# A vision block on one core: first tokens of the shared expert parts moved ahead of the routing matmuls, with another order of output matmuls

## The chip, the core and the metric

The kernel runs on one core of a Trainium2 chip. The core has five engines, each with its own instruction queue that is worked off in order: TensorE (PE, matmuls into the eight banks of PSUM), VectorE (DVE), ScalarE (ACT), GpSimd (POOL) and SyncE (SP, which here only issues DMAs). They meet through semaphores. The metric is the device time of one execution in microseconds (us); the time of a kernel is the median of several executions.

## What is computed

A patch embedding, a layer norm with attention, and a layer norm with a mixture of experts, on 32 images of 16 tokens each (T = 512 tokens, width 256). The second half is what the change touches:

```python
h = h + attention(layernorm(h))            # 16 heads of 64, causal over the 16 tokens
x = layernorm(h)                           # 512 x 256
shared = silu(x @ shared_gate_w.T) * (x @ shared_up_w.T) @ shared_down_w.T     # inner width 256
w = softmax(x @ router_weight.T)           # 32 experts
top_idx = top_k(w + e_score_bias, 6)
top_w = take(w, top_idx) / sum(...)        # combine[t, e] holds these weights, 0 elsewhere
gate, up = split(einsum('th,eih->tei', x, gate_up_proj))                       # inner width 128
y = einsum('tei,ehi->teh', silu(gate) * up, down_proj)
h = h + einsum('teh,te->th', y, combine) + shared
```

## The kernel before

Tokens lie in four tiles of 128 (NT = 4, tile t). Each float32 operand of a matmul is split into a high part, rounded to the fast matmul type by ScalarE (`..._hi`), and a low part, the difference, made by GpSimd or VectorE (`..._lo`). A product is then three matmuls: high by high, and the two mixed ones.

Attention goes over eight groups of two heads (NG = 8). For each group TensorE makes queries, keys, scores and, once VectorE has turned the softmax, `values(g)`. ScalarE copies the result to `o_full` and `o_hi`; GpSimd makes `o_lo` for groups 0 to 5 in its own loop (lines 1159 to 1168: low half of the output weights of group g, `o_lo` of group g - 2, the softmax product of group g), VectorE makes it for groups 6 and 7. `output(g, tiles)` (from line 586) waits for `o_hi`, `o_lo` and the weights of the group and adds three matmuls for each tile into the tile's bank (U_BANK: 6, 7, 0, 1). When group 7 has been added to a tile, VectorE normalises it (`second_norm`, line 1412, in six parts for each tile, in an order that a list writes out): add the residual, statistics, summary, reciprocal of the root that ScalarE takes, `xn`, and for tiles 2 and 3 the low part of the transposed tile. TensorE turns each normalised tile (`transpose_tile`, line 495), ScalarE copies it to `xt_hi` (and, for tiles 0 and 1, to `xt_full`, from which GpSimd makes `xt_lo`, semaphore `xt_lo_first`). `keep_warm` issues matmuls on zeros whose results nobody reads; `add_residual(t)` puts h of tile t, turned, into the banks 4 and 5 where the result grows.

The mixture is worked off as items. Items 0 and 1 are the two halves of the shared expert (called parts 0 and 1 below), items 2 to 7 are the experts that come first by their bias (PEEL = 8 items). For an item `gate(j)` and `up(j)` are six matmuls each over all 512 tokens into a bank for even and a bank for odd items; `silu`, `h_make`, `h_high` and `h_low` make the inner activations, `down(j)` multiplies them into banks 4 and 5. Item weights are split by `gate_up_high` and `down_high` on ScalarE and `gate_up_low` and `down_low` on GpSimd; the buffers hold two items, so `gate_up_high(j)` waits for `up_mm` of item j - 2. `gate(j)` waits for the silu of item j - 2, whose bank it overwrites. SyncE loads an item's weights into one of four raw buffers once the two low halves of the item four before it are done (line 419).

The routing matmuls (line 687) need all four turned tiles. Behind them ScalarE copies the logits, TensorE turns them (line 767), VectorE subtracts the maximum, ScalarE takes the exponential, VectorE chooses six experts (`chosen`, line 1484). TensorE's matmuls with `chosen` (lines 781 and 785, "keys" below) give each token's place and each expert's count; then come the list of experts that are used (`place`, line 794), the turned weights (line 800) and `comb_t`, which SyncE stores to DRAM and reads back as broadcast rows (`load_row`, line 423). Each item from 4 on multiplies by such a row. Twelve further experts with few tokens go through a gathered path; its start on TensorE is `turn` (line 733, "the turns"), which needs the first row.

All this is one order written out by hand in each engine's queue. The order of TensorE from the end of attention to the routing matmuls in the kernel before: outputs of groups 0 to 2 on tiles 0 and 1, `values(5)`, group 3 on tiles 0 and 1, groups 0 to 3 on tiles 2 and 3, `values(6)`, groups 4 and 5 on all tiles, values of group 7 for tiles 0 and 1, groups 6 and 7 on tiles 0 and 1 with group 6 on tile 2, values of group 7 for tiles 2 and 3, the rest of the outputs, then residuals, transposes and warm matmuls in turns.

Of the kernel before, what the change touches and what calls it, by code (L numbers as in the profile page):

```python
# [51 lines left out]
def vit_block(nc, xp_d, w_tok_d, b_tok_d, wq_d, wk_d, wv_d, wu_d, bu_d, router_d, ebias_d, experts_d,  # L52
# [26 lines left out]
    with ExitStack() as ctx:  # L79
# [279 lines left out]
        def gate_bank(j):  # L359
            return banks[0 if j % 2 == 0 else 6]  # L360

        def up_bank(j):
            return banks[1 if j % 2 == 0 else 7]
# [3 lines left out]
        X2_BANK = [2, 3, 6, 7]  # L367
# [97 lines left out]
        def _(pe):  # L465
# [29 lines left out]
            def transpose_tile(nth, t, bank):  # L495
                pe.wait_ge(xn_ready, nth * NT + t + 1)
                for k in range(KD):
                    mm = pe.transpose(banks[bank][:, k * P:(k + 1) * P], xn[:, t, k * P:(k + 1) * P], ident)
# [137 lines left out]
            output(3, [0, 1])  # L636

            pe.wait_ge(sc_out, NG - 1)
            for g in range(4):
                output(g, [2, 3])  # L640
            values(NG - 2)
            output(NG - 4)
            output(NG - 3)
# [4 lines left out]
            output(NG - 2, [0, 1])  # L648
            output(NG - 2, [2])
# [4 lines left out]
            output(NG - 2, [3])  # L654
            keep_warm(1, 3)
            output(NG - 1, [2, 3])
            keep_warm(1, 3)
# [6 lines left out]

            add_residual(0)
            add_residual(1)
            keep_warm(1, 3)
            add_residual(2)
            transpose_tile(1, 0, X2_BANK[0])
            add_residual(3)  # L670
            transpose_tile(1, 1, X2_BANK[1])
            keep_warm(2, 0)
            transpose_tile(1, 2, X2_BANK[2])
            keep_warm(1, 0)
            transpose_tile(1, 3, X2_BANK[3])
            keep_warm(2, 0)
# [4 lines left out]
            pe.wait_ge(xt_hi_ok, 2 * NT)  # L681
            for i in range(3 * KD):
                p, k = i // KD, i % KD
                if i == 2 * KD:
                    pe.wait_ge(xt_lo_first, 2)
# [4 lines left out]

            def half_item(j, b, half, bank, done):
                for i in range(3 * KD):
                    k, p = i // 3, i % 3
                    at = k * 2 * P + half * P
                    ws = (ex_hi, ex_hi, ex_lo)[p][:, b % 2, at:at + P]
                    xs = (xt_hi, xt_lo, xt_hi)[p][:, k, :]
                    mm = pe.matmul(bank, ws, xs, start=(i == 0), stop=(i == 3 * KD - 1))  # L697
                mm.then_inc(done, 1)

            def gate(j, b):  # L700
# [4 lines left out]
                half_item(j, b, 0, gate_bank(b), gate_mm)  # L705

            def up(j, b):
                if not (type(j) is int and j < 2):
                    pe.wait_ge(hm_ok, j - 1)
                half_item(j, b, 1, up_bank(b), up_mm)  # L710
# [53 lines left out]
            gate(0, 0)  # L764
# [10 lines left out]
            up(0, 0)  # L775
            gate(1, 1)
            up(1, 1)
# [10 lines left out]
            gate(2, 2)  # L788
# [3 lines left out]
            up(2, 2)  # L792
# [9 lines left out]
            gate(3, 3)  # L802
# [86 lines left out]
        def _(act):  # L889
# [145 lines left out]
            root(1, 1)  # L1035
            root(1, 2)
            xt_high(1, 0, X2_BANK[0])
# [607 lines left out]
```

## Time and profile before

| | us |
|---|---|
| median of 3 runs | 156.31 (156.24 to 156.56) |
| the profiled execution | 156.96 |
| its span, first to last instruction | 155.1 |
| TensorE busy | 144.3 (93%) |
| VectorE busy | 98.8 (64%) |
| ScalarE busy | 77.0 (50%) |
| GpSimd busy | 55.8 (36%) |
| mean granted clock of TensorE | 0.994 of full speed |

Times in the rows are microseconds from the start of the span; L598 is line 598 of the kernel. Matmuls overlap each other, so the distance between two starts is the cost of one, and the time printed beside a matmul is longer. PEld is the loading of a matmul's stationary operand. A wait in brackets is idle time of the engine just before the instruction, with what ended it.

### The profile page before, as it was taken

The numbers are of one execution on the slowest core, as the hardware profiler recorded it, in microseconds if no ns is written. First come the engines' busy times: TensorE is split into PE (matmuls) and PEld (weight loads), VectorE is DVE, ScalarE is ACT, GpSimd is POOL, SyncE is SP. The second block draws the span as 40 slices with busy tenths as digits, with TensorE's granted clock in tenths as the row PEclk, the third lists the DMA queues.
The fourth block names the chain that finished last, engine by engine and source line by source line (L and its number), as shares of the span: only waits on it lengthen the run. The fifth ranks groups of instructions, "written<-read, shape, count | busy, mean of one in ns | idle before, by whom it ended". The sixth has DMA issues, their size and how long they took to land. (4 is left out here: it accounts for less than half of the span.)

```text
span 155.1 us, 2742 instructions
## 1 busy us (share of the span) xinstructions
PE 144.3 (93%) x941; PEld 110.5 (71%) x943; DVE 98.8 (64%) x249; ACT 77.0 (50%) x152; POOL 55.8 (36%) x57
## 2 busy tenths in 40 slices
PE   6999999979999999969879899999999999999990
PEld 1899587857788777759768796777646589758670
DVE  2493883791569999999996884586658623343600
ACT  4598439653434664575315544686445075314402
POOL 7000602993103644674360009335429205320200
PEclk9999999999999999999999999999999999999997
DMA  2999993840000000049980000410323720000003
GB/s 29 358 386 413 368 320 155 262 141 0 4 0 0 2 4 0 0 117 295 325 285 0 4 2 2 142 61 0 106 64 91 197 39 0 4 0 0 0 8 135
DMA packets 8146, 16.74 MB, mean 108 GB/s; under 512 B 1185, under 2 KB 3106, under 8 KB 8130
## 3 DMA queue, kind: packets, MB, share of 16 engines
q1 hardware_dynamic: 8130, 16.55, 32.6%
q8 instruction: 8, 0.13, 0.3%
q14 instruction: 8, 0.07, 0.1%
HBM read 15.95 MB, written 0.59 MB: 107 GB/s over the span
## 5 line engine op out<-in xcount | busy, mean ns | idle before, releaser
L1136 POOL TENSOR_TENSOR ex_lo<-xp,ex_hi 128x512 fp32r<-128x512 f32 (+1 forms) x16 | 17.5, 1108 | 27.1 <-ACT ex_hi L891 27.1
L1344 DVE SCALAR_TENSOR_TENSOR sc<-score_ps,consts 32x256 f32<-32x256 f32 (+1 forms) x36 | 13.7, 390 | 6.8 <-PE score_ps L562 6.3
L548 PE MATMUL bank<-xt_hi,wqk_hi 128*128 128x512 f32 x32 | 13.3, 415 | 1.0 <-DVE wqk_lo L1225 1.0
L548 PE MATMUL bank<-xt_hi,wqk_lo 128*128 128x512 f32 x32 | 12.5, 392 | 0.0
L548 PE MATMUL bank<-xt_lo,wqk_hi 128*128 128x512 f32 x32 | 12.5, 392 | 0.0
L1393 DVE STREAM_TRANSPOSE p_t<-pn 32x256 f32<-32x256 f32 x28 | 12.2, 434 | 0.3
L570 PE MATMUL bank<-p_t,v_sb 128*64 128x128 f32 x128 | 9.0, 280 | 3.2 <-DVE p_t L1393 3.0
L1167 POOL TENSOR_TENSOR pn<-pr,ri 128x256 f32<-128x256 f32 x7 | 4.3, 617 | 18.7 <-DVE ri L1385 18.7
L570 PEld LDWEIGHTS bank<-p_t,v_sb 128*64 128x64 f32 x128 | 6.8, 136 | 5.5 <-DVE p_t L1393 3.6
L891 ACT ACTIVATE ex_hi<-xp 128x512 fp32r<-128x512 f32 (+1 forms) x16 | 8.0, 520 | 3.8 <-PE bank L722 3.0
L1003 ACT ACTIVATE q_t<-bank 128x512 f32<-128x512 f32 x8 | 4.8, 599 | 9.7 <-PE bank L548 9.7
L562 PE MATMUL score_ps<-k_t,q_t 64*128 64x128 f32 x128 | 9.3, 285 | 0.0
L562 PEld LDWEIGHTS score_ps<-k_t,q_t 64*128 64x128 f32 x128 | 7.8, 187 | 1.9 <-issue 1.9
L1225 DVE TENSOR_TENSOR hm_lo<-stage,hm_hi 128x512 fp32r<-128x512 f32 x8 | 6.6, 825 | 4.0 <-ACT hm_hi L891 3.9
L1136 POOL TENSOR_TENSOR wu_lo<-stage,wu_hi 128x256 fp32r<-128x256 f32 x8 | 6.8, 853 | 5.7 <-ACT wu_hi L891 5.7
L1005 ACT ACTIVATE k_t<-bank 128x512 f32<-128x512 f32 x8 | 4.8, 598 | 7.2 <-PE bank L548 7.2
L548 PEld LDWEIGHTS bank<-xt_hi,wqk_hi 128*128 128x128 f32 x32 | 6.0, 187 | 3.2 <-issue 1.5
L1136 POOL TENSOR_TENSOR o_lo<-stage,o_hi 128x512 fp32r<-128x512 f32 x6 | 7.8, 1292 | 0.9 <-ACT o_hi L891 0.9
L891 ACT ACTIVATE hm_hi<-stage 128x512 fp32r<-128x512 f32 x8 | 5.0, 629 | 5.3 <-DVE stage L1225 5.2
L1136 POOL TENSOR_TENSOR wqk_lo<-stage,wqk_hi 128x2048 fp32r<-128x2048 f32 x1 | 4.6, 4632 | 8.0 <-ACT wqk_hi L891 8.0
L548 PEld LDWEIGHTS bank<-xt_hi,wqk_lo 128*128 128x128 f32 x32 | 6.0, 188 | 1.4
L697 PE MATMUL score_ps<-xt_hi,ex_hi 128*128 128x512 f32 x16 | 6.9, 433 | 0.0
(229 smaller groups left out, 389.3 us busy)
## 6 DMA issues: line engine op xcount, KB each, us to landing
light_w<-expert_weights SPq DMA_DIRECT2D x10, 384.0 KB, 4.3
xp<-expert_weights SPq DMA_DIRECT2D x8, 384.0 KB, 3.1
xp<-patches_t SPq DMA_DIRECT2D x6, 256.0 KB, 4.0
stage<-w_v SPq DMA_DIRECT2D x1, 1024.0 KB, 6.2
stage<-w_q SPq DMA_DIRECT2D x1, 1024.0 KB, 8.6
stage<-w_k SPq DMA_DIRECT2D x1, 1024.0 KB, 12.1
stage<-w_u SPq DMA_DIRECT2D x1, 1024.0 KB, 6.1
stage<-combine_rows SPq DMA_DIRECT2D x4, 256.0 KB, 3.4
```

The source lines that it names most:

```text
L548: mm = pe.matmul(banks[bank], ws, xs, start=(i == 0), stop=(i == 3 * KD - 1))
L562: mm = pe.matmul(score_ps[g % 2][:, (a * NT + t) * P:(a * NT + t + 1) * P], q_t[rows, g % 2, t * P:(t + 1) * P], k_t[rows, g % 2, t * P:(t ...
L570: mm = pe.matmul(banks[bank][HEAD * a:HEAD * (a + 1), t * P:(t + 1) * P], v_sb[:, t, (2 * g + a) * HEAD:(2 * g + a + 1) * HEAD], p_t[:, g ...
L697: mm = pe.matmul(bank, ws, xs, start=(i == 0), stop=(i == 3 * KD - 1))
L891: nc.scalar.activation(dst, src, ACT.Copy).then_inc(done, 1)
L1003: nc.scalar.activation(q_t[:, g % 2, :], banks[6], ACT.Copy).then_inc(q_ok, 1)
L1005: nc.scalar.activation(k_t[:, g % 2, :], banks[7], ACT.Copy).then_inc(k_ok, 1)
L1136: pool.tensor_tensor(dst, src, hi.bitcast(F32), ALU.subtract).then_inc(done, 1)
L1167: pool.tensor_tensor(pn[:, :, :], pr[:, g % 2], ri[:, :].unsqueeze(2).broadcast_to([P, A8, BLOCK]), ALU.mult).then_inc(pn_ok, 1)
L1225: return dve.tensor_tensor(out, a, b, op)
L1344: ins = dve.scalar_tensor_tensor(out=dst, in0=block, scalar=SCORE_SCALE, in1=masks, op0=ALU.mult, op1=ALU.add)
L1393: ins = dve.transpose(p_t[rows, g % 2, :, rows], pn[rows, :])
```

## The change

- The gate and up banks change places: even items use 6 and 7, odd items 0 and 1. The transposes of tiles 2 and 3 use banks 2 and 3 like those of tiles 0 and 1, and wait until ScalarE has copied these.
- TensorE's outputs: groups 3, 4 and 5 on tiles 0 and 1 follow `values(5)`; then groups 0 and 1 on tiles 2 and 3, `values(6)`, groups 2 and 3 on tiles 2 and 3, group 6 on tiles 0 and 1; values of group 7 for tiles 0 and 1, group 4 on tiles 2 and 3, group 7 on tiles 0 and 1; after the last values groups 5, 6 and 7 on tiles 2 and 3.
- `half_item` takes a range of tokens. `first_tokens(j)` makes gate and up of shared part j for the 256 tokens of tiles 0 and 1, `rest_of_tokens(j)` for the others. `first_tokens(0)` stands behind the transposes of tiles 0 and 1, `first_tokens(1)` behind those of tiles 2 and 3, then the routing matmuls, `rest_of_tokens(0)`, the logits' transposes, `rest_of_tokens(1)`.
- `gate(2)` and the residuals of tiles 2 and 3 move ahead of the key matmuls, `up(2)` to the place of `gate(2)`, `gate(3)` to the place of `up(2)`. Two of eight warm matmuls remain.
- ScalarE: roots and copies of the tiles take turns; `gate_up_high(2)` stands ahead of the exponential, `gate_up_high(3)` and `silu(1)` ahead of `h_high(0)`.
- GpSimd: the low halves of the gate and up weights of items 0 and 1 stand ahead of `xt_lo` of tiles 0 and 1.
- VectorE: the normalisation of tiles 0 and 1 is finished ahead of tile 2's first part; `h_low(0)` stands ahead of one sum.

```diff
@@ -357,14 +357,14 @@
         def gate_bank(j):
-            return banks[0 if j % 2 == 0 else 6]
+            return banks[6 if j % 2 == 0 else 0]
         def up_bank(j):
-            return banks[1 if j % 2 == 0 else 7]
+            return banks[7 if j % 2 == 0 else 1]
...
         X1_BANK = [4, 5, 6, 7]
-        X2_BANK = [2, 3, 6, 7]
+        X2_BANK = [2, 3, 2, 3]
         LAST_BANK = [5, 4]
@@ -494,6 +494,8 @@
                 pe.wait_ge(xn_ready, nth * NT + t + 1)
+                if nth == 1 and t >= 2:
+                    pe.wait_ge(xt_hi_ok, NT + t - 1)
                 for k in range(KD):
@@ -633,28 +635,27 @@
             values(NG - 3)
-            output(3, [0, 1])
+            for g in range(3, NG - 2):
+                output(g, [0, 1])
             pe.wait_ge(sc_out, NG - 1)
-            for g in range(4):
+            for g in range(2):
                 output(g, [2, 3])
             values(NG - 2)
-            output(NG - 4)
-            output(NG - 3)
+            for g in range(2, 4):
+                output(g, [2, 3])
+            output(NG - 2, [0, 1])
...
             values_of(NG - 1, (0, 1), LAST_BANK[0])
-            output(NG - 2, [0, 1])
-            output(NG - 2, [2])
+            output(4, [2, 3])
             output(NG - 1, [0])
...
             values_of(NG - 1, (2, 3), LAST_BANK[1])
-            output(NG - 2, [3])
-            keep_warm(1, 3)
-            output(NG - 1, [2, 3])
-            keep_warm(1, 3)
+            for g in range(5, NG - 1):
+                output(g, [2, 3])
@@ -662,52 +663,64 @@
+            def half_item(b, half, bank, cols=slice(0, T)):
+                for i in range(3 * KD):
+                    k, p = i // 3, i % 3
+                    at = k * 2 * P + half * P
+                    ws = (ex_hi, ex_hi, ex_lo)[p][:, b % 2, at:at + P]
+                    xs = (xt_hi, xt_lo, xt_hi)[p][:, k, cols]
+                    mm = pe.matmul(bank[:, cols], ws, xs, start=(i == 0), stop=(i == 3 * KD - 1))
+                return mm
+
+            def first_tokens(j):
+                pe.wait_ge(gu_hi_ok, j + 1)
+                pe.wait_ge(gu_lo_ok, j + 1)
+                half_item(j, 0, gate_bank(j), slice(0, 2 * P))
+                half_item(j, 1, up_bank(j), slice(0, 2 * P))
+
+            def rest_of_tokens(j):
+                half_item(j, 0, gate_bank(j), slice(2 * P, T)).then_inc(gate_mm, 1)
+                half_item(j, 1, up_bank(j), slice(2 * P, T)).then_inc(up_mm, 1)
+
+            output(NG - 1, [2, 3])
             add_residual(0)
...
             keep_warm(1, 3)
-            add_residual(2)
             transpose_tile(1, 0, X2_BANK[0])
-            add_residual(3)
             transpose_tile(1, 1, X2_BANK[1])
-            keep_warm(2, 0)
+            keep_warm(1, 7)
+            pe.wait_ge(xt_hi_ok, NT + 2)
+            pe.wait_ge(xt_lo_first, 2)
+            first_tokens(0)
             transpose_tile(1, 2, X2_BANK[2])
-            keep_warm(1, 0)
             transpose_tile(1, 3, X2_BANK[3])
-            keep_warm(2, 0)
+            pe.wait_ge(h2_ok, NT)
+            first_tokens(1)
...
             pe.wait_ge(xt_hi_ok, 2 * NT)
+            pe.wait_ge(xt_lo_ok, 2 * NT - 3)
             for i in range(3 * KD):
...
                 if i == 2 * KD:
-                    pe.wait_ge(xt_lo_first, 2)
                     pe.wait_ge(xt_lo_ok, 2 * NT - 2)
...
-
-            def half_item(j, b, half, bank, done):
-                for i in range(3 * KD):
-                    k, p = i // 3, i % 3
-                    at = k * 2 * P + half * P
-                    ws = (ex_hi, ex_hi, ex_lo)[p][:, b % 2, at:at + P]
-                    xs = (xt_hi, xt_lo, xt_hi)[p][:, k, :]
-                    mm = pe.matmul(bank, ws, xs, start=(i == 0), stop=(i == 3 * KD - 1))
-                mm.then_inc(done, 1)
...
                     pe.wait_ge(silu_ok, j - 1)
-                half_item(j, b, 0, gate_bank(b), gate_mm)
+                half_item(b, 0, gate_bank(b)).then_inc(gate_mm, 1)
...
                     pe.wait_ge(hm_ok, j - 1)
-                half_item(j, b, 1, up_bank(b), up_mm)
+                half_item(b, 1, up_bank(b)).then_inc(up_mm, 1)
@@ -761,7 +774,7 @@
-            gate(0, 0)
+            rest_of_tokens(0)
             pe.wait_ge(lt_ok, 1)
@@ -772,9 +785,10 @@
             mm.then_inc(lt_mm, 1)
-            up(0, 0)
-            gate(1, 1)
-            up(1, 1)
+            rest_of_tokens(1)
+            gate(2, 2)
+            add_residual(2)
+            add_residual(3)
             pe.wait_ge(chosen_ok, 1)
@@ -785,11 +799,11 @@
             mm.then_inc(cnt_mm, 1)
-            gate(2, 2)
+            up(2, 2)
             pe.wait_ge(act_ok, 1)
...
             down(0, 0)
-            up(2, 2)
+            gate(3, 3)
             pe.wait_ge(place_ok, 1)
@@ -799,7 +813,6 @@
             mm.then_inc(ct_mm, 1)
-            gate(3, 3)
             down(1, 1)
@@ -1033,22 +1046,23 @@
             root(1, 1)
+            xt_high(1, 0, X2_BANK[0])
             root(1, 2)
-            xt_high(1, 0, X2_BANK[0])
+            xt_high(1, 1, X2_BANK[1])
             root(1, 3)
-            for t in range(1, NT):
-                xt_high(1, t, X2_BANK[t])
+            xt_high(1, 2, X2_BANK[2])
+            xt_high(1, 3, X2_BANK[3])
             act.wait_ge(rt_mm, 1)
             nc.scalar.activation(logits_t[:, :], banks[2][0:E, :], ACT.Copy).then_inc(lt_ok, 1)
+            gate_up_high(2, 2)
             act.wait_ge(rt_sub, 1)
             nc.scalar.activation(re_[:, :, :], rl[:, :, :], ACT.Exp).then_inc(rt_exp, 1)
-            gate_up_high(2, 2)
             silu(0, 0)
+            gate_up_high(3, 3)
+            silu(1, 1)
             h_high(0, 0)
...
             split_hi(token_key[:, :], banks[2][0:E, :], key_ok)
-            gate_up_high(3, 3)
-            silu(1, 1)
             down_high(2, 2)
@@ -1166,22 +1180,23 @@
                                        ALU.mult).then_inc(pn_ok, 1)
+            def gate_up_low(j, b):
+                pool.wait_ge(gu_hi_ok, j + 1)
+                split_lo(ex_lo[:, b % 2, 0:GU], raw[:, b, 0:GU], ex_hi[:, b % 2, 0:GU], gu_lo_ok)
+
+            def down_low(j, b):
+                pool.wait_ge(dn_hi_ok, j + 1)
+                split_lo(ex_lo[:, b % 2, GU:ITEM], raw[:, b, GU:ITEM], ex_hi[:, b % 2, GU:ITEM], dn_lo_ok)
+
+            gate_up_low(0, 0)
+            gate_up_low(1, 1)
             for r in range(2):
...
-
-            def gate_up_low(j, b):
-                pool.wait_ge(gu_hi_ok, j + 1)
-                split_lo(ex_lo[:, b % 2, 0:GU], raw[:, b, 0:GU], ex_hi[:, b % 2, 0:GU], gu_lo_ok)
-
-            def down_low(j, b):
-                pool.wait_ge(dn_hi_ok, j + 1)
-                split_lo(ex_lo[:, b % 2, GU:ITEM], raw[:, b, GU:ITEM], ex_hi[:, b % 2, GU:ITEM], dn_lo_ok)
-
-            gate_up_low(0, 0)
-            for j in range(1, PEEL):
+            down_low(0, 0)
+            for j in range(2, PEEL):
                 if j < 3:
@@ -1431,7 +1446,7 @@
             o_low_half(1)
-            for t, part in ((0, 2), (1, 1), (0, 3), (1, 2), (2, 0), (0, 4), (1, 3), (2, 1), (1, 4), (3, 0),
+            for t, part in ((0, 2), (1, 1), (0, 3), (1, 2), (0, 4), (1, 3), (1, 4), (2, 0), (2, 1), (3, 0),
                             (2, 2), (3, 1), (2, 3), (3, 2), (2, 4), (3, 3), (3, 4), (2, 5), (3, 5)):
@@ -1489,8 +1504,8 @@
             settle()
+            h_low(0, 0)
             done(dve.tensor_reduce(r4[:, 3, :], picked[:, :, :], AX_X, ALU.add))
-            h_low(0, 0)
             settle()
...
             settle()
```

## Rows read from the trace of the kernel before

**Rows 1.** The page: 40 equal slices of 3.9 us; then TensorE's waits of the whole span.

```profile
PE   6999999979999999969879899999999999999990
PEclk9999999999999999999999999999999999999997
PE bank L570 <- DVE p_t L1393: 3.0, 3, 1.3
```

**Rows 2.** The chain that ended last: start, us, what it was.

```profile
112.64 0.73 POOL ex_lo L1136
...
115.13 2.37 DMA combine_rows<-v_sb
...
123.67 0.87 PE score_ps L733 x6
```

**Rows 3.** Timeline, 74 to 90 us: start, us, engine, line, operation, tiles.

```profile
75.62 0.39 PE L598 MATMUL bank<-wu_hi,o_hi 128*128 128x256 f32 x1
75.84 0.28 PE L598 MATMUL bank<-wu_lo,o_hi 128*128 128x256 f32 x1
75.96 0.28 PE L598 MATMUL bank<-wu_hi,o_lo 128*128 128x256 f32 x1
...
78.67 1.32 POOL L1136 TENSOR_TENSOR o_lo<-stage,o_hi 128x512 fp32r<-128x512 f32 x1
...
80.61 1.09 PE L570 MATMUL bank<-p_t,v_sb 128*64 128x128 f32 x16 [1.14 <-DVE p_t L1393]
...
86.24 1.24 DVE L1367 STREAM_TRANSPOSE p_t<-pn 32x128 f32<-32x128 f32 x4
```

**Rows 4.** Timeline, 90 to 95 us, from the residuals to the routing matmuls.

```profile
90.19 1.05 PE L662 MATMUL bank<-consts,h 128*128 128x128 f32 x8
...
91.74 0.38 PE L498 MATMUL score_ps<-consts,xn 128*128 128x128 f32 x2
...
92.63 0.59 PE L468 MATMUL score_ps<-warm 128*128 128x512 bf16 x2
...
92.90 1.47 POOL L1136 TENSOR_TENSOR xt_lo<-stage,xt_hi 128x256 fp32r<-128x256 f32 x2 [12.90 <-ACT xt_hi L891]
...
94.83 0.70 PE L687 MATMUL score_ps<-xt_hi,rt_hi 128*128 128x512 f32 x2
```

**Rows 5.** Timeline, 104 to 111 us: VectorE's h_low of parts 0 and 1, GpSimd's split of item 4.

```profile
104.02 0.69 DVE L1225 TENSOR_TENSOR hm_lo<-stage,hm_hi 128x512 fp32r<-128x512 f32 x1
...
108.94 1.84 POOL L1136 TENSOR_TENSOR ex_lo<-xp,ex_hi 128x512 fp32r<-128x512 f32 x1 [0.92 <-ACT ex_hi L891]
...
109.59 1.73 DVE L1225 TENSOR_TENSOR hm_lo<-stage,hm_hi 128x512 fp32r<-128x512 f32 x1
```

**Rows 6.** Timeline, 96 to 103 us, from gate(0) to the key matmuls.

```profile
96.30 0.39 PE L697 MATMUL score_ps<-xt_hi,ex_hi 128*128 128x512 f32 x1
...
98.31 0.50 PE L697 MATMUL score_ps<-xt_hi,ex_hi 128*128 128x512 f32 x1
...
99.07 0.31 ACT L1044 ACTIVATE re<-rl 128x128 f32<-128x128 f32 x1 [0.69 <-DVE rl L1225]
...
100.05 0.63 ACT L891 ACTIVATE ex_hi<-xp 128x512 fp32r<-128x512 f32 x1 [0.67 <-PE score_ps L697]
...
100.70 1.28 ACT L991 ACT_TABLE_LOAD   x1
...
101.90 0.24 DVE L1484 TENSOR_SCALAR chosen<-rest 128x128 bf16<-128x128 f32 x1
102.00 0.60 ACT L991 ACTIVATE stage<-score_ps 128x512 f32<-128x512 f32 x1
...
102.64 0.72 PE L781 MATMUL score_ps<-before_b,chosen 128*32 128x512 bf16 x4
```

**Rows 7.** Timeline of TensorE near the start of the kernel, matmuls of 256 columns.

```profile
8.14 1.05 PE L489 MATMUL score_ps<-wu_lo,o_hi 128*128 128x256 f32 x4
...
8.99 1.05 PE L489 MATMUL score_ps<-wu_hi,o_hi 128*128 128x256 f32 x4
```

## What was predicted

> **What bounds the kernel now.** I read the busy shares by slices first, then the waits, then the chain that ended last, then the timeline from 74 to 124 us, where the diff lies. TensorE's granted clock stands at full level in all slices but the last, and its longest wait in the stretch that matters is 1.3 us [rows 1]. So TensorE is nearly always fed, and what counts is what could take that away. The chain shows one place: when the second product of shared part 1 has ended, GpSimd makes the low half of part 3's down weights at 112.64; that releases SyncE's queue, which stores the combine rows at 115.13 and reads them back, and TensorE starts the turns at 123.67 [rows 2]. From the turns on the code is unchanged and TensorE runs almost without gaps. From that product, down(1), to the turns TensorE's own list is nearly as long as this path, and its order is unchanged. So the end moves by what down(1) moves, and the whole diff lies ahead of it. I follow one quantity, the lateness against the rows of before, from the attention's last outputs to down(1).
>
> **Part 1, outputs of tiles 0 and 1 first.** The new list puts output(5) on tiles 0 and 1 right behind groups 3 and 4. One output of two tiles is six matmuls, 0.12 us apart, with 0.22 behind the first [rows 3]. Group 3 starts at 75.62, so TensorE comes to group 5 at 75.62 + 0.10 + 12 x 0.12 = 77.2. But output(5) needs o_lo of group 5, and GpSimd makes it at 78.67 in 1.32 us, until 79.99 [rows 3]; GpSimd is not made earlier by anything in the diff, as its own order there hangs on VectorE's softmax. In the kernel before, this output stood behind values(6), which covered the wait. Now the rest of TensorE's queue stands behind the wait, values(6) first: 80.04 + 0.82 for group 5, + 1.44 for twelve matmuls of tiles 2 and 3, + 0.09 gives values(6) at 82.4 where it was 80.61 [rows 3], 1.75 late. Between values(6) and the next values stood 24 output matmuls and now stand 18: 6 x 0.12 = 0.72 comes back. So the first half of group 7, and behind it VectorE's last transposes (86.24 before [rows 3]) and the normalisation, are 1.0 late.
>
> **Part 2, first tokens.** VectorE's transposes take 1.24, so the last values start at 88.5 and take 0.6 (half of the sixteen's 1.09 [rows 3]). Behind them TensorE now has groups 5, 6 and 7 on tiles 2 and 3: 89.1 + 0.1 + 18 x 0.12 = 91.4. Two residuals (0.9; eight matmuls took 1.05 with their tail [rows 4]) and one warm matmul (0.2; two took 0.59 with theirs) put the transposes of tile 0 at 92.7, where they were 91.74 [rows 4]. That six warm matmuls (1.2) and two residuals go from here is in this count. first_tokens(0) needs both xt_lo_first. ScalarE's copies and GpSimd's two splits behind the transposes keep their lengths: GpSimd's end of 92.90 + 1.47 = 94.37 [rows 4] becomes 95.35. TensorE is done with tile 1's transpose at 93.4 and waits 1.9. Then come 24 matmuls of 256 columns (0.12, from the outputs' rows, which are as wide), split by the transposes of tiles 2 and 3 (0.45), with three starts of 0.1: 95.4 + 2.88 + 0.45 + 0.3 = 99.0. The routing matmuls start there instead of at 94.83 [rows 4]: 4.2 late. Of this 2.9 is work done early. The first tokens do not even run beside the normalisation by this count: tile 3's is over by 95.5, as its vector steps go behind those of tile 1 and its root behind tile 0's copies.
>
> GpSimd's first weight splits now run beside tiles 0 and 1 on VectorE. Their price lies between nothing and 1.04 (1.73 - 0.69, what one subtraction of VectorE lost beside GpSimd [rows 5]); I take nothing, since they fall on transposes and on additions from PSUM, while the row is one with SBUF operands alone. SyncE's loads of items 4 and 5 wait for these splits and go about 1 us earlier; their readers come over 10 us later.
>
> **Part 3, router and bank exchange.** The remaining tokens take 12 x 0.12 + 0.1 = 1.54 where six whole matmuls take 1.47 (94.83 to 96.30 [rows 4, 6]), so what follows is 4.25 late. On ScalarE gate_up_high(2) now stands ahead of the exponential and waits for up_mm 1, which the last matmul of rest_of_tokens(0) gives: it starts at 99.0 + 1.47 + 1.54 + 0.1 = 102.1, takes 0.63, and behind it the exponential's table load takes 1.28 [rows 6], until 104.1. The exponential's input is there at 99.07 + 4.25 = 103.3; so it starts at 104.1 instead of 99.07, 5.0 late, and "chosen" ends at 101.90 + 0.24 + 5.0 = 107.15 [rows 6].
>
> Then silu(0) needs its table. In the rows the load starts at 100.70 and the silu at 102.00, so a switch costs 1.30 [rows 6]; behind the exponential (0.31) silu(0) runs from 105.7 to 106.3. The Trainium skill, ScalarE: Activation LUTs, section "What ACT_TABLE_LOAD costs", puts a switch at about 2.66 us, a load and a drain. By that rule two switches on this path would add 2.7 us to the sum below; the rows, with nothing visible between load and silu, speak against it.
>
> gate(2) now stands ahead of the choice of experts and waits for silu(0), whose bank it overwrites. rest_of_tokens(1) starts at 98.31 + 4.25 = 102.6 (up(0)'s place [rows 6]), so TensorE is through it at 104.1 and stands until 106.35, with the two moved residuals and the key matmuls behind it. Then 1.47 for gate(2) and 0.9 for the residuals: the key matmuls start at 108.75, where they were 102.64 [rows 6]: 6.1 late. Without silu(0) in the way the choice would set them, 5.0 late at most.
>
> **Part 4, from the keys to down(1).** up(2) takes gate(2)'s place and gate(3) takes up(2)'s, each of the same length. gate(3) is gone from in front of down(1): 1.47 less work. But down(1)'s third pass needs hm_lo(1), which VectorE makes behind the list and the combine rows; it was ready at 111.32, as 0.69 of work took 1.73 beside GpSimd's split of item 4 [rows 5]. Both engines keep their order there, so I take the same meeting: hm_lo(1) is 6.1 late, and the 1.47 turn into a wait. If they do not meet, 1.04 comes back.
>
> **Sum.** 1.0 at the last values, 4.2 at the router (2.9 of it work done early), 5.0 at the exponential, 6.1 at the keys and the turns. The profiled execution has a span of 155.1 and 1.86 around it: 155.1 + 6.1 + 1.86 = 163.1. It lies 0.65 over the median of the runs; on that median, 156.31, the forecast is 162.4.
>
> **Rivals.** (A) TensorE's clock falls. The change makes waits of 2.8, 1.9, 2.25 and some 1.8; the longest before was 1.3, at full level. In the last slice, where TensorE is idle, the row shows the lower level of 1.2 GHz for part of it [rows 1]. At that level matmuls of 256 columns start (8.99 - 8.14) / 4 = 0.21 apart instead of 0.12 [rows 7], 0.43 of the time lost. The low stretch at the start of the kernel reached to 9.8, so one fall costs between 0 and 9.8 x 0.43 = 4.2; I take 1.8, nearer to a short stretch since TensorE has work at once: 164.2. The Trainium skill, TensorE: Matmul & The Clock Gate, section "What's actually happening", says that the throttled state is the default and activity releases it; the last slice agrees. Chance 0.22. (B) VectorE's split does not meet GpSimd's, and the wait ahead of down(1) shrinks by 1.04: 161.4; with the exponential's table loaded ahead of the copy too (0.8), 160.6. Chance 0.15. (C) On the other side: TensorE's amount of work sets the end and the waits do not bind. Six warm matmuls less (1.2), four times 1.54 for 1.47 (0.28 more): 155.4. It decides at 93.4, by whether both xt_lo_first stand when TensorE comes; GpSimd's row ends them at 94.37 even without lateness, so little speaks for it: 0.05. (D) Nothing moves, because an earlier entry of SyncE's queue holds the store of the rows: 0.02; the store follows GpSimd's split by under 2 us, which is queue work. (E) Switches of 2.66, as on the page named above: 165.1, 0.01, since the rows show 1.30.
>
> **How the numbers follow.** Forecast 0.55, A 0.22, B 0.15, C 0.05, D 0.02, E 0.01. The range takes in B down to 160.5 and A up to 165.0, and leaves out C, D, E and the far end of A. Faster by over 0.2% is C, 0.05; within 0.2% (about what a measurement of this kernel can tell from no change) is D, 0.02; slower is the rest, 0.93.
>
> **What would show it.** Right: a wait of 2.8 us on TensorE ended by GpSimd's o_lo, one of 1.9 by GpSimd's xt_lo, one of 2.2 ahead of gate(2) by ScalarE's silu; router 4 us and keys 6 us later; the same distance as before from down(1) to the turns. Wrong: o_lo(5) over before 77.2; silu(0) done before 104; hm_lo(1) in 0.69; or a granted clock below full level between 77 and 125, which would be A.

## The result, and the profile after

| | changed | before |
|---|---|---|
| median, us | 164.45 (163.80 to 166.66, 4 runs) | 156.44 (156.24 to 157.71, 4 runs) |
| ratio | 1.048 [1.0405, 1.0556] | |
| the profiled execution, and its span | 164.41, 162.6 | 156.96, 155.1 |
| TensorE busy | 145.9 (90%) | 144.3 (93%) |
| mean granted clock | 0.979 | 0.994 |

Ratios and their intervals, here and below, leave out executions more than 1.5% above the fastest of the same kernel; medians and ranges hold all of them.

The change costs 8.0 us, where 6.1 were forecast. First the page of the changed kernel: TensorE's busy share and granted clock in 40 slices of 4.07 us, which answer to [rows 1].

```profile
PE   7999899799999999697399959949989999999990
PEclk9999999999999999999969995999999999999999
```

Then TensorE's waits from 74 to 125 us (what waited, for what: us in total, times, the longest):

```profile
PE bank L600 <- issue: 2.9, 2, 2.7
PE bank L672 <- ACT stage L1004: 2.3, 1, 2.3
PE bank L672 <- ACT xt_hi L904: 1.9, 1, 1.9
PE bank L735 <- DVE hm_lo L1240: 0.6, 1, 0.6
```

The three waits that the prediction names are there, 2.7, 1.9 and 2.3 long, where it had 2.8, 1.9 and 2.25. The fourth is there too, but at 0.6 instead of about 1.5. And the clock line has two digits below 9 where [rows 1] has none inside the kernel. The windows of 2 us of the changed kernel place the two falls (columns: busy time of each engine with its count of instructions, then the granted clock, DMA share, GB/s):

```profile
80.00:82.00 2.00, 2.00 (x14) 2.00 (x13) 1.83 (x7) 0.00 (x0) 0.00 (x0) 0.65 0.13 51
82.00:84.00 2.00, 2.00 (x16) 1.77 (x16) 0.31 (x1) 0.00 (x0) 0.00 (x0) 0.50 0.00 0
...
96.00:98.00 2.00, 1.54 (x12) 1.57 (x13) 0.51 (x1) 0.00 (x0) 1.80 (x3) 0.92 0.01 4
98.00:100.00 2.00, 2.00 (x12) 2.00 (x10) 0.84 (x2) 0.77 (x2) 0.00 (x0) 0.50 0.55 157
100.00:102.00 2.00, 2.00 (x11) 1.89 (x11) 0.01 (x1) 0.00 (x0) 0.00 (x0) 0.73 0.70 234
...
106.00:108.00 2.00, 0.39 (x4) 0.19 (x2) 1.20 (x6) 1.96 (x4) 0.38 (x1) 1.00 0.00 0
108.00:110.00 2.00, 1.32 (x6) 1.13 (x7) 1.93 (x13) 1.54 (x3) 0.87 (x1) 1.00 0.04 8
```

A clock of 0.50 is 1.2 GHz. Each fall begins about one microsecond after TensorE has taken up work again behind a wait: the first behind the wait for o_lo, the second behind the wait for xt_lo. Behind the third wait, of much the same length (106.4 to 108.7), the clock stays full. The rows of the timeline, from the last outputs of group 3 to the routing matmuls:

```profile
75.25 0.39 PE L600 MATMUL bank<-wu_hi,o_hi 128*128 128x256 f32 x1
...
78.29 1.31 POOL L1150 TENSOR_TENSOR o_lo<-stage,o_hi 128x512 fp32r<-128x512 f32 x1
79.69 0.36 PE L600 MATMUL bank<-wu_hi,o_hi 128*128 128x256 f32 x1 [2.75 <-issue]
...
80.79 0.41 PE L600 MATMUL score_ps<-wu_hi,o_lo 128*128 128x256 f32 x1
81.01 0.41 PE L600 MATMUL score_ps<-wu_hi,o_hi 128*128 128x256 f32 x1
...
83.06 1.55 PE L572 MATMUL bank<-p_t,v_sb 128*64 128x128 f32 x16
...
93.75 0.60 PE L500 MATMUL score_ps<-consts,xn 128*128 128x128 f32 x4
...
94.90 1.46 POOL L1150 TENSOR_TENSOR xt_lo<-stage,xt_hi 128x256 fp32r<-128x256 f32 x2 [2.12 <-ACT xt_hi L904]
96.46 0.36 PE L672 MATMUL bank<-xt_hi,ex_hi 128*128 128x256 f32 x1 [1.90 <-ACT xt_hi L904]
...
101.32 0.63 PE L709 MATMUL score_ps<-xt_hi,rt_hi 128*128 128x512 f32 x2
```

GpSimd's o_lo ends at 79.60 and output(5) starts 0.09 later, so "issue" is the wait for GpSimd. The matmuls at 80.79 and 81.01 start 0.22 apart, where those at full clock take 0.12 [rows 3]. At 94.90 GpSimd makes both xt_lo, until 96.36, and first_tokens(0) starts 0.10 later, so there too the engine named is not the one that came last. Then from the exponential to down(1):

```profile
104.37 0.63 ACT L904 ACTIVATE ex_hi<-xp 128x512 fp32r<-128x512 f32 x1 [0.88 <-PE bank L672]
105.02 1.28 ACT L1059 ACT_TABLE_LOAD   x1
106.32 0.31 ACT L1059 ACTIVATE re<-rl 128x128 f32<-128x128 f32 x1
106.64 1.28 ACT L1004 ACT_TABLE_LOAD   x1
107.94 0.60 ACT L1004 ACTIVATE stage<-bank 128x512 f32<-128x512 f32 x1
...
108.68 0.47 PE L672 MATMUL bank<-xt_hi,ex_hi 128*128 128x512 f32 x1 [2.29 <-ACT stage L1004]
...
109.13 1.30 POOL L1150 TENSOR_TENSOR ex_lo<-xp,ex_hi 128x512 fp32r<-128x512 f32 x1 [2.75 <-ACT ex_hi L904]
...
109.14 1.37 DVE L1499 TENSOR_SCALAR chosen<-rest 128x128 bf16<-128x128 f32 x1
...
111.13 0.72 PE L795 MATMUL score_ps<-before_b,chosen 128*32 128x512 bf16 x4
...
117.01 1.29 POOL L1150 TENSOR_TENSOR ex_lo<-xp,ex_hi 128x512 fp32r<-128x512 f32 x1 [0.50 <-ACT ex_hi L904]
...
118.08 0.77 DVE L1240 TENSOR_TENSOR hm_lo<-stage,hm_hi 128x512 fp32r<-128x512 f32 x1
```

ScalarE's order is as forecast: copy, load, exponential, load, silu, and gate(2) starts 0.14 behind the silu. Two rows differ from [rows 5, 6]: `chosen` takes 1.37 instead of 0.24, and hm_lo(1) takes 0.77 instead of 1.73. Last, the chain that ended last, which answers to [rows 2]: the same path through GpSimd's split, the store and the rows.

```profile
120.17 0.73 POOL ex_lo L1150
...
122.66 2.42 DMA combine_rows<-v_sb
...
131.21 0.87 PE score_ps L746 x6
```

### The profile page after: what moved, and what is told of

Same layout as the page of the kernel before. It is cut to its first block and busy times, and to the rows that moved or that the text cites. A ratio compares the mean times of both kernels' runs of the same rounds, so it can differ in the third digit from the quotient of the medians.

```text
span 162.6 us, 2784 instructions
## 1 busy us (share of the span) xinstructions
PE 145.9 (90%) x959; PEld 113.9 (70%) x961; DVE 98.7 (61%) x249; ACT 76.8 (47%) x152; POOL 55.3 (34%) x57
## 5 line engine op out<-in xcount | busy, mean ns | idle before, releaser
L672 PE MATMUL bank<-xt_hi,ex_hi 128*128 128x512 f32 (+1 forms) x20 | 7.6, 382 | 4.2 <-ACT stage L1004 2.3
L572 PEld LDWEIGHTS bank<-p_t,v_sb 128*64 128x64 f32 x128 | 7.3, 143 | 4.5 <-DVE p_t L1408 2.3
L672 PEld LDWEIGHTS bank<-xt_hi,ex_hi 128*128 128x128 f32 x20 | 3.7, 187 | 6.5 <-issue 3.9
L672 PE MATMUL score_ps<-xt_hi,ex_hi 128*128 128x512 f32 (+1 forms) x20 | 8.1, 405 | 0.0
L1240 DVE TENSOR_TENSOR hm_lo<-stage,hm_hi 128x512 fp32r<-128x512 f32 x8 | 5.6, 698 | 3.9 <-ACT hm_hi L904 3.9
```

What stands on the lines that cost most here:

```text
L572: mm = pe.matmul(banks[bank][HEAD * a:HEAD * (a + 1), t * P:(t + 1) * P], v_sb[:, t, (2 * g + a) * HEAD:(2 * g + a + 1) * HEAD], p_t[:, g ...
L672: mm = pe.matmul(bank[:, cols], ws, xs, start=(i == 0), stop=(i == 3 * KD - 1))
L1240: return dve.tensor_tensor(out, a, b, op)
```

## The experiments

The theory: the waits are as forecast, and the clock falls behind some of them, at 1.5 to 2 us a fall. The rivals are that the falls cost nothing (later waits take them in), and that another part of the change carries the loss. Diffs are against the changed kernel unless said.

**One wait taken away.** `output(5)` on tiles 0 and 1 goes behind `values(6)` again.

```diff
-            for g in range(3, NG - 2):
+            for g in range(3, NG - 3):
                 output(g, [0, 1])
...
             for g in range(2, 4):
                 output(g, [2, 3])
+            output(NG - 3, [0, 1])
             output(NG - 2, [0, 1])
```

> The changed kernel with one output moved back: group 5 on tiles 0 and 1 behind values(6) and groups 2 and 3. Theory (the wait for GpSimd's o_lo, with the clock's fall behind it, is on the path): values(6) starts near 80.3 instead of 83.06, the first half of group 7 near 84.4 instead of 86.96, the routing matmuls 2.6 us earlier, the time 161.8. Rival (the wait is paid by later slack, the loss lies in splitting the tokens): 164.4, within 0.5.

Measured: 161.86 (161.45 to 162.22), ratio 1.0318 [1.0274, 1.0361]. The wait is gone, 2.6 us with it; the other waits stay. The time is the expected one, but not for the expected reason. `values(6)` now waits 1.86 itself, and a fall from about 81.3 to 84.7 follows, so there still is a fall near the place of the first. It is the second that is missing: behind the wait for xt_lo, again 1.90 long, the clock stays full in this trace. So the 2.6 are not the price of this wait and its own fall.

**One wait filled.** Twelve warm matmuls ahead of `output(5)`; the wait itself stays.

```diff
-            for g in range(3, NG - 2):
+            for g in range(3, NG - 3):
                 output(g, [0, 1])
+            pe.wait_ge(o_full_ok, NG - 3)
+            keep_warm(12, 4)
+            output(NG - 3, [0, 1])
```

> The changed kernel with twelve warm matmuls in the wait ahead of output(5) on tiles 0 and 1. The wait stays. Theory (the clock falls because of this wait, and the low stretch of 80.6 to 84.0 costs 1.5): granted clock 1.00 in 80 to 85, values(6) near 82.0, time 162.9. Rival (the fall costs nothing beyond the wait): 164.4, within 0.5.

Measured: 162.33 (161.35 to 163.94), ratio 1.038 [1.0304, 1.0456]. Two executions have a mean clock of 1.00 and took 161.35 and 161.65, 161.50 on the mean; one has 0.987 and took 163.01, 1.5 longer, and one has 0.988 and took 163.94. The profiled execution (161.35) has no fall before the end, though its waits of 1.9 and 2.2 stay empty. So one program with the same waits comes with and without a fall, and the rival that a fall costs nothing is unlikely. The mean clock alone doesn't say where it was low: executions of the kernel before with 0.986 and 0.988 took 156.58 and 156.50, no more than others.

**The other wait filled.** Nine warm matmuls instead of one ahead of `first_tokens(0)`.

```diff
-            keep_warm(1, 7)
+            keep_warm(9, 7)
```

> The changed kernel with nine warm matmuls instead of one ahead of first_tokens(0). The wait for xt_lo_first stays. Theory (the second fall, low from 97.7 to 101.1, costs 1.45): clock 1.00 in 96 to 102, the routing matmuls near 99.9 instead of 101.32, time 163.0. Rival (the path there is set by ScalarE and VectorE, TensorE's pace is covered): 164.4, within 0.5.

Measured: 165.39 (163.86 to 166.44), ratio 1.0503 [1.0418, 1.0589]; a miss. The second fall is gone from its place, and another one stands behind the wait for silu(0), which had none in the changed kernel. The windows of this kernel:

```profile
97.00:99.00 2.00, 1.83 (x16) 1.64 (x15) 0.44 (x1) 0.00 (x0) 1.73 (x3) 1.00 0.01 4
...
107.00:109.00 2.00, 0.94 (x2) 0.83 (x3) 1.90 (x14) 1.91 (x4) 0.49 (x1) 0.68 0.00 0
109.00:111.00 2.00, 2.00 (x7) 1.56 (x6) 1.67 (x3) 0.50 (x1) 0.79 (x1) 0.50 0.04 8
```

The waits ahead of gate(2) are alike in the two kernels (2.24 here, 2.29 there). So here filling one wait moved the fall to the next.

**All three waits filled.** The two edits above and ten warm matmuls ahead of `gate(2)`.

```diff
             rest_of_tokens(1)
+            keep_warm(10, 2)
             gate(2, 2)
```

> The changed kernel with warm matmuls in each of its three waits: 12 ahead of output(5) on tiles 0 and 1, 9 ahead of first_tokens(0), 10 ahead of gate(2). Theory (the clock falls in whichever wait is left empty, and each fall costs some 1.5 us): granted clock full in 75 to 124, routing matmuls near 98.3, keys near 108.3, time 161.4, and the executions lie closer together than those of the changed kernel. Rival (the falls cost nothing, since later waits take them in): 164.4. If a fall comes elsewhere all the same: 163.

Measured: 161.90 (161.28 to 162.48), ratio 1.0338 [1.0294, 1.0383]: 2.5 below the changed kernel, and a spread of 1.2 where that one has 2.9. The profiled execution has a clock of 1.00 up to 159 us and starts the outputs of group 3 at 75.28, within 0.03 of the changed kernel. The waits are still there, only filled, so the 2.5 are the price of the falls: the rival that they cost nothing is out. The rows show what the waits alone cost:

```profile
82.05 1.09 PE L572 MATMUL bank<-p_t,v_sb 128*64 128x128 f32 x16
...
92.27 0.60 PE L500 MATMUL score_ps<-consts,xn 128*128 128x128 f32 x4
...
98.28 0.63 PE L712 MATMUL score_ps<-xt_hi,rt_hi 128*128 128x512 f32 x2
...
103.29 0.31 ACT L1063 ACTIVATE re<-rl 128x128 f32<-128x128 f32 x1
...
108.10 0.72 PE L799 MATMUL score_ps<-before_b,chosen 128*32 128x512 bf16 x4
...
127.96 0.88 PE L749 MATMUL score_ps<-consts,back 128*128 128x128 f32 x6
```

**The silu taken out of the way.** TensorE's order behind `rest_of_tokens(1)` as in the kernel before, with ten warm matmuls in the wait.

```diff
             rest_of_tokens(1)
-            gate(2, 2)
             add_residual(2)
             add_residual(3)
+            keep_warm(10, 2)
...
-            up(2, 2)
+            gate(2, 2)
...
-            gate(3, 3)
+            up(2, 2)
...
             mm.then_inc(ct_mm, 1)
+            gate(3, 3)
             down(1, 1)
```

> The changed kernel with TensorE's order behind rest_of_tokens(1) as in the kernel before: keys ahead of gate(2), gate(2) ahead of the first product, gate(3) ahead of the second, and ten warm matmuls while VectorE chooses. Theory (gate(2) waits for silu(0) and holds the keys): keys right behind the choice, near 110.6 instead of 111.13, as the choice itself ended at 110.5; time 163.9, and hm_lo(1) may meet GpSimd's split again (up to 1 more). Rival (the wait for silu(0) costs its whole 2.3): 162.1.

Measured: 164.14 (163.08 to 164.43), ratio 1.0451 [1.0392, 1.0509], so nothing gained, though the profiled execution has one fall (from 95.9 to 99.3) where that of the changed kernel has two. Three rows say why:

```profile
109.64 0.72 PE L795 MATMUL score_ps<-before_b,chosen 128*32 128x512 bf16 x4 [1.09 <-DVE chosen L1500]
...
115.97 1.83 POOL L1151 TENSOR_TENSOR ex_lo<-xp,ex_hi 128x512 fp32r<-128x512 f32 x1 [0.91 <-ACT ex_hi L905]
...
116.62 1.73 DVE L1241 TENSOR_TENSOR hm_lo<-stage,hm_hi 128x512 fp32r<-128x512 f32 x1
```

The keys wait for `chosen` instead, which here too takes 1.34 beside GpSimd's split; from router to keys it is 9.20 instead of 9.81. And hm_lo(1) takes 1.73 again, so what was gained at the keys is lost ahead of down(1). The pair below whose four executions each have a clock of 0.994 or more (the outputs as before) prices this order without falls.

**Parts alone.** First the kernel before with the new order of outputs (the part of the change's diff between `values(NG - 3)` and `add_residual`; one of the two warm matmuls there stays); second the kernel before with the banks exchanged (the two lines of `gate_bank` and `up_bank`); third the changed kernel with the outputs as before.

> The kernel before with the new order of outputs alone; all else as before. Theory (1.0 by the wait for o_lo, 1.5 by the clock's fall, both passed on to the end): 159.0, or 157.5 if the clock stays up. Rival (the new order alone costs nothing): 156.4.

Measured: 159.49 (157.94 to 160.25), ratio 1.017 [1.0084, 1.0257]. The wait is the same 2.74, and a fall follows. One execution has a clock of 1.00 and took 157.94; the three others have 0.985 or 0.986 and took 159.42 to 160.25. So the wait alone costs 1.1 against 156.81 (one execution), and with its fall 2.9.

> The kernel before with the gate and up banks exchanged and nothing else. Theory: no wait changes, 156.4 within 0.3. Rival (the exchange makes gate(0) and gate(1) wait for other readers of their banks): 1 us slower or more.

Measured: 156.83 (10 runs) against 156.81, ratio 1.0009 [0.9974, 1.0044]. No effect.

> The changed kernel with the outputs in the order of before; first tokens, norm order, router and keys as changed. Theory: transposes of tile 0 near 91.4, no fall of the clock before 95, time 162.0 if the second fall stays, 160.6 if it goes. Rival (the loss lies behind the first tokens only): 164.4.

Measured: 161.04 (160.55 to 161.18), ratio 1.029 [1.0234, 1.0347], at a clock of 0.998 to 1.00 in all executions. So what is left of the change costs 4.2 without a fall. With the keys' order of before and warm matmuls on top (both edits as above):

> As the run before it, with nine warm matmuls ahead of first_tokens(0) and the keys ahead of gate(2) with ten warm matmuls. What is left of the change is the first tokens, their norm order and ScalarE's order. Theory: 159.9, so 3.5 us remain that come from the first tokens' wait for xt_lo and the late tiles 2 and 3. Rival (those are covered by the work done early): 156.4 to 157.

Measured: 160.95 (160.75 to 161.65), ratio 1.0291 [1.0228, 1.0353]; the expected 1.1 did not come, for the same two reasons as above (keys wait 1.04 for `chosen`, hm_lo(1) takes 1.73).

**The first tokens.** Both kernels have the outputs in the order of before. In one, `first_tokens(1)` moves behind the routing matmuls; in the other there are no first tokens.

```diff
             transpose_tile(1, 3, X2_BANK[3])
             pe.wait_ge(h2_ok, NT)
-            first_tokens(1)
...
             mm.then_inc(lt_mm, 1)
+            first_tokens(1)
             rest_of_tokens(1)
```

> The changed kernel with the outputs in the order of before, and first_tokens(1) moved behind the turning of the logits, ahead of rest_of_tokens(1). Theory (whatever TensorE does ahead of the routing matmuls delays the chain through exponential, choice and list, and is not repaid): routing matmuls about 1.45 earlier than with the outputs' order alone, at 96.1, and time 159.6. Rival (work done early comes back behind the routing matmuls): 161.0, no change.

Measured: 160.59 (160.50 to 162.31, 5 runs), ratio 1.0249 [1.0209, 1.0289]. The gain of 1.4 did not come; 0.45 against 161.04 lies within the two intervals. The profiled execution has a fall from 94.3 to 101.1, over all of this stretch; beneath its two rows stands VectorE's row of the kernel with `first_tokens(1)` in place (outputs as before), at full clock:

```profile
95.83 1.05 PE L500 MATMUL score_ps<-consts,xn 128*128 128x128 f32 x4
97.56 1.19 PE L708 MATMUL score_ps<-xt_hi,rt_hi 128*128 128x512 f32 x2 [0.67 <-DVE xt_lo L1240]
```

```profile
96.55 0.76 DVE L1240 TENSOR_TENSOR xt_lo<-score_ps,xt_hi 128x256 fp32r<-128x256 f32 x2 [2.23 <-ACT xt_hi L904]
```

From the transposes of tiles 2 and 3 to the routing matmuls it is 1.73, and 1.86 with the 12 matmuls of first_tokens(1) between (95.71 to 97.57, in the kernel with the outputs as before). The two aren't at one clock: the four transposes take 1.05 at the low one and 0.60 at the full one, so at full clock the 1.73 would be shorter. But the kernel with first_tokens(1) has VectorE's last low half at 97.31, only 0.26 ahead of its routing matmuls, which wait for these halves too. So first_tokens(1) mostly fills the wait for the copies and low halves of tiles 2 and 3, in line with 0.45 where 1.4 were expected.

```diff
-            pe.wait_ge(xt_hi_ok, NT + 2)
-            pe.wait_ge(xt_lo_first, 2)
-            first_tokens(0)
...
-            first_tokens(1)
...
-            rest_of_tokens(0)
+            gate(0, 0)
...
-            rest_of_tokens(1)
-            gate(2, 2)
+            up(0, 0)
+            gate(1, 1)
+            up(1, 1)
```

> The changed kernel with the outputs in the order of before and without any first tokens: gate and up of both shared parts whole, in their old places behind the routing matmuls, with the old order of the key matmuls and of ScalarE's splits. What is left of the change: the banks, VectorE's order of the normalisation, ScalarE's order of roots and copies, GpSimd's weight splits ahead of xt_lo, the two residuals moved back. Theory (the loss of 4.2 us that is left without the outputs' order is the first tokens and the wait for xt_lo ahead of them): routing matmuls at 95.6, time 157.2; with a fall of the clock in the idle time ahead of tile 2's turning 158.7. Rival (the order of the normalisation carries the loss): 160 or more.

Measured: 10 executions in two groups. Three with a clock of 0.996 to 0.998 took 157.00, 157.43 and 157.65 (mean 157.4); seven with 0.977 to 0.989 took 159.19 to 160.40, the profiled one among them. The ratio is 1.0066 [1.002, 1.0113], the median of all ten 159.43. Without a fall 0.8 is left of the change against 156.58, so first tokens, with the orders of TensorE and ScalarE that belong to them, carry 161.04 - 157.4 = 3.6 of the 4.2. By the medians it is only 1.6, as seven of the ten pay for a fall here and none of the four there. The rival that the order of the normalisation carries the loss is out. In the trace the transposes of tile 2 start at 93.42, and at 95.71 where first_tokens(0) and its wait stand ahead of them.

**A version of the kernel before.** By the chain of [rows 2] the store of the combine rows stands behind the load of item 7 in SyncE's queue. Here it goes ahead; nothing of the change is in it.

```diff
-            for j in range(RAW, PEEL):
+            def load_item(j):
...
+            for j in range(RAW, PEEL - 1):
+                load_item(j)
...
             sp.dma_start(comb_d, comb_t[:, :]).then_inc(comb_out, 16)
+            load_item(PEEL - 1)
             sp.wait_ge(comb_out, 16)
```

> The kernel before with one edit: in SyncE's queue the store of the combine rows stands ahead of the load of item 7, which waits for GpSimd's split of item 3's down weights. Theory (by the chain of before, the rows are on the path to the turns, but TensorE's own list is nearly as long): the store goes some 3.5 us earlier, the turns are bound by TensorE's list and move from 123.67 to about 123.3, time 0.3 to 0.4 below before. First rival (the path through the store is what sets the end, with TensorE's list well behind it): 1 us or more below. Second rival (the store is hidden anyway): no difference.

Measured: 156.19 (155.71 to 156.73, 12 runs) against 156.58 (23 runs), ratio 0.9967 [0.9945, 0.9988]. SyncE's queue and the chain of this kernel:

```profile
109.79 0.35 SPq L434 DMA_DIRECT2D combine_rows<-v_sb  x1
114.14 0.35 SPq L397 DMA_DIRECT2D xp<-expert_weights  x1
115.26 3.60 SPq L427 DMA_DIRECT2D stage<-combine_rows  x4
```

```profile
111.38 0.73 PE bank L726 x2
...
123.41 0.66 PE score_ps L737 x6
```

The store is issued at 109.79 instead of 115.13 [rows 2]. The rows are read back only 3 us earlier (115.26, 118.21 before), since the load of item 7 now stands ahead of them. The chain runs on TensorE alone from down(1) to the turns. It beats both kernels, by 0.4 and by about 8.

## Why the prediction was right, and where it was not

The sign and the place were right: all four waits came where Parts 1 to 4 put them, and the forecast of 162.4 was 2.05 below 164.45, which its range held. The size of two steps was wrong, in opposite directions, and that the range held is in part luck: the waits alone came out 1.5 below the forecast (4.63 at the turns instead of 6.1), and two falls of the clock put 3.3 on top. The range's lower end was rival B alone and its upper end rival A alone, with one fall; what came was B together with A twice. Two of the prediction's own signs of being wrong were seen, a granted clock of 0.50 between 77 and 125, and hm_lo(1) in 0.77, near its 0.69. Lateness against the rows of before, with every trace aligned at the first output of group 3 (75.62 before [rows 3], 75.25 in the changed kernel, 75.28 with all waits filled):

| event, time before | changed | waits alone (all filled) | forecast |
|---|---|---|---|
| values(6), 80.61 [rows 3] | 2.82 | 1.78 | 1.75 |
| transposes of tile 0, 91.74 [rows 4] | 2.38 | 0.87 | 0.96 |
| routing matmuls, 94.83 [rows 4] | 6.86 | 3.79 | 4.2 |
| exponential, 99.07 [rows 6] | 7.62 | 4.56 | 5.0 |
| key matmuls, 102.64 [rows 6] | 8.86 | 5.80 | 6.1 |
| the turns, 123.67 [rows 2] | 7.91 | 4.63 | 6.1 |

**Part 1** held to 0.03 at values(6) and to 0.09 at the transposes, in the column where the clock stays full. The wait and its end came as worked out (79.69, forecast 80.04 less 0.37).

**Part 2** held to 0.4 at the routing matmuls, and the wait of 1.9 is exact. Of the 2.9 that "is work done early" the half in first_tokens(1) costs the routing matmuls little, as it mostly fills a wait; by the two kernels on the first tokens, what makes them late is the turning of tiles 2 and 3 behind first_tokens(0) and its wait. The price of nothing for GpSimd's splits beside VectorE was near: xn of tile 0 took 0.79 and that of tile 1 0.42, where each took 0.40 in the kernel before, so the splits cost 0.4 on the one and next to nothing on the other.

**Part 3** held: from routing matmuls to exponential +0.77 (forecast 0.8), from there to the keys +1.24 (1.1). A switch costs 1.30 by the rows (105.02 to 106.32, 106.64 to 107.94). The Trainium skill, ScalarE: Activation LUTs, section "What ACT_TABLE_LOAD costs", counts about 2.66 for one; the rows decide for 1.30, and rival E falls with that. What failed is the last sentence, that without silu(0) in the way the keys would be 5.0 late at most, 0.8 more than the routing matmuls. With silu(0) out of the way the keys lose 1.39 behind the routing matmuls (9.20 against 7.81 before). The term left out: `chosen` is stretched by 1.13 beside GpSimd's split of item 3, which gate_up_high(3) now releases earlier. In the changed kernel gate(2)'s wait hides this; once that wait was taken out it bound at once.

**Part 4** is the step that failed below the sum: "Both engines keep their order there, so I take the same meeting". The order is kept, the distance is not. hm_lo(1) starts 6.95 behind the keys in both kernels; GpSimd's split of item 4 starts 6.30 behind them before [rows 5, 6] and 5.88 after (117.01 - 111.13). With 0.42 less the split is over 0.22 after hm_lo(1) has started, and hm_lo(1) takes 0.77. In the kernel with the keys' old order, and in that without first tokens, where up(2) stands in its old place, the distance is 6.33 and 6.30, and hm_lo(1) takes 1.73. ScalarE's copy for item 4 waits for up_mm of item 2. With up(2) in its old place this wait is in the rows (0.30, ended by up(2), with the keys' old order; 0.31 without first tokens); in the changed kernel, with up(2) one place earlier, the copy follows ScalarE's work ahead of it without a wait (116.32). So the earlier up(2) explains the shift. This is rival B at about its 1.04 less: with the waits alone the lateness shrinks from 5.80 at the keys to 4.63 at the turns.

**Rival A** is the step that failed above the sum. It had one fall at 1.8 with a chance of 0.22; there were two in the profiled execution. By the table's first two columns the first costs 1.5 (2.38 less 0.87, at the transposes) and the second 1.6 more (6.86 less 3.79 is 3.07, at the routing matmuls). Between executions of one program it is 1.5 (one wait filled), 1.5 to 2.3 (outputs alone) and 1.8 (no first tokens, 159.19 against 157.4). So the price was near, and the count and the chance were too low. With every wait filled 2.5 of the 8.0 is gone. The working of the price had a wrong reading in it: the matmuls of [rows 7] do start 0.21 apart, but the granted clock over them reads full [rows 1], so no row shows a low stretch up to 9.8. That spacing is nevertheless that of the low clock, 0.22 at 0.50 in the changed kernel. That the clock falls behind some of these waits and not behind others was not settled: it differs between executions of one program.

**The sum of the parts.** The outputs' order alone costs 2.7 and the rest alone 4.2, together 6.9 of 8.0. The difference of 1.1 fits the second fall, which the rest alone does not show; that it is all of it is only argued. Divided the other way, the 7.91 at the turns are 4.63 of waits and 3.28 of falls in the traces; by the medians, 5.3 (161.90 against 156.58) and 2.5.

The path from down(1) to the turns "nearly as long" on TensorE held: with the store out of the way the end moved by 0.4 and TensorE's list set it.

## What to carry to other kernels

Cost a moved step by its waits, then give each new wait on TensorE a second price, that of a fall of the clock behind it (waits of 1.9 to 2.75 us had one here in some executions, at 1.5 to 2.3 us each), and add these up over all the waits; warm matmuls in one wait alone may only move the fall. Work put early beside a stage is worth something only if the engine would stand there otherwise: in front of a chain of short steps on other engines it delays the chain, and filling a wait behind it is what a moved block can do for free. What two engines cost each other depends on their distance: here a shift of 0.42 us took away 0.96 of one instruction.

## What was not expected of the hardware

**The same wait, with and without a fall.** The wait for o_lo (2.7 us) was followed by a fall in three of four executions of the kernel with the outputs' order alone, and not in the fourth, by their mean clocks. Two rows of the kernel with the keys' old order show it in a trace: the wait is 2.75, and values(6) behind it take 1.09, where they took 1.55 in the fall of the changed kernel.

```profile
80.29 0.36 PE L600 MATMUL bank<-wu_hi,o_hi 128*128 128x256 f32 x1 [2.75 <-issue]
...
82.61 1.09 PE L572 MATMUL bank<-p_t,v_sb 128*64 128x128 f32 x16
```

Waits of 2.24 and 2.29 ahead of gate(2) gave a fall in one kernel's profiled execution and none in the other's. So a kernel with such waits has no one time: 163.80 to 166.66 here, against 160.55 to 161.18 where only the waits of 2.0 and 2.2 were left and no execution had a fall.

**VectorE stands still beside GpSimd.** `chosen` started at 109.14, GpSimd's split at 109.13; the split ended at 110.43 and `chosen` at 110.51, where it had taken 0.24 before [rows 6]. It was held for the length of the other instruction. Even the 0.24 is in part such a hold, for in the kernel before a split ends at 102.05, 0.15 after `chosen` has begun:

```profile
100.76 1.29 POOL L1136 TENSOR_TENSOR ex_lo<-xp,ex_hi 128x512 fp32r<-128x512 f32 x1 [2.53 <-ACT ex_hi L891]
```

In all fourteen profiled kernels `chosen` ends 0.08 to 0.09 behind the split beside it. The Trainium skill, SBUF — State Buffer, section "Who interferes with whom", says that these two engines share a pair of SBUF ports, that one instruction holds it to its end while the other blocks, and that VectorE's tensor_scalar can, under conditions on its operands, be such an instruction; the trace agrees for `chosen`. Two subtractions went otherwise: in the kernel before hm_lo(1) lost 1.04, and the split, though it had begun first, lost 0.55 too (1.84 [rows 5] against 1.29 in the changed kernel).
